# Chunked attention on eight cores: one product for gram and scores, q by tokens, and a new order of the slot

**Profiler page.** One profiled execution on the slowest core, in us unless ns is written; L12 is line 12 of the kernel. 1 busy time (PEld: TensorE's weight loads), 2 busy tenths in 40 slices (PEclk: granted clock), 3 DMA queues, 4 the chain that ended last, 5 costly groups with the idle time before them and its releaser, 6 DMA issues. The chain is left out here.

```text
span 1444.5 us, 72407 instructions; the slowest of 8 cores (1428.1 to 1444.5 us)
## 1 busy us (share of the span) xinstructions
PE 1171.2 (81%) x31168; PEld 764.6 (53%) x31168; DVE 973.2 (67%) x1357; ACT 805.5 (56%) x1187; POOL 686.7 (48%) x566
## 2 busy tenths in 40 slices
PE   2678888888888888988888888886567779877787
PEld 0445565555555555555555555554334456544665
DVE  2256776676766677666766666765678577795776
ACT  0155555555555555655555555554338876498765
POOL 3176666765666766776656776675301000011000
PEclk9789999999999999999999999996758899987999
DMA  9812222222222222222222222113115394751948
GB/s 161 145 38 44 46 47 53 47 44 46 46 49 48 48 47 45 52 51 44 45 46 49 48 48 41 28 30 75 32 61 168 95 288 140 228 172 33 297 125 240
DMA packets 75174, 122.37 MB, mean 85 GB/s; under 512 B 13408, under 2 KB 38000, under 8 KB 74864
## 3 DMA queue, kind: packets, MB, share of 16 engines
q1 hardware_dynamic: 48128, 92.30, 21.2%
q0 software_dynamic: 26736, 25.44, 13.3%
HBM read 117.93 MB, written 41.94 MB: 111 GB/s over the span
## 5 line engine op out<-in xcount | busy, mean ns | idle before, releaser
L809 DVE CAST W<-psW 128x1024 bf16<-128x1024 f32 x160 | 195.0, 1219 | 101.4 <-PE psW L604 99.8
L404 ACT CAST B<-psX 128x1024 bf16<-128x1024 f32 x128 | 129.8, 1014 | 85.8 <-PE psX L572 85.7
L805 DVE TENSOR_TENSOR AI<-A,eye 128x1024 bf16<-128x1024 bf16 x160 | 117.7, 752 | 44.9 <-ACT A L400 43.9
L1072 POOL TENSOR_TENSOR psel<-permT_sb,gmask_sb 128x256 bf16<-128x256 bf16 x32 | 19.8, 620 | 262.5 <-DVE permT_sb L1304 227.6
L488 PE MATMUL psD<-wk_sb,xnf 128*128 128x512 bf16 x512 | 127.0, 393 | 18.6 <-DMA wk_sb<-wkT 12.5
L521 PE MATMUL psD<-xnf,wq_sb 128*128 128x128 bf16 x2048 | 131.5, 223 | 11.9 <-DMA wq_sb<-wqT 5.9
L497 PE MATMUL psD<-wv_sb,xnf 128*128 128x512 bf16 x512 | 130.7, 390 | 11.9 <-DMA wv_sb<-wvT 10.6
L400 ACT CAST A<-psX 128x1024 bf16<-128x1024 f32 x128 | 130.3, 1018 | 16.1 <-PE psX L572 15.8
L547 PE MATMUL psD<-wo_sb,o_fm 128*128 128x512 bf16 x512 | 132.4, 394 | 1.3 <-issue 1.0
L359 POOL TENSOR_TENSOR Ms_sb<-M_sb,b 128x1024 bf16<-128x1024 bf16 x31 | 68.7, 2215 | 132.8 <-DVE M_sb L854 132.8
L521 PEld LDWEIGHTS psD<-xnf,wq_sb 128*128 128x128 bf16 x2048 | 119.4, 100 | 16.8 <-issue 14.1
(11 more groups left out here) (137 smaller groups left out, 2588.4 us busy)
## 6 DMA issues: line engine op xcount, KB each, us to landing
ring<-f1d SPq DMA_DIRECT2D x64, 256.0 KB, 4.2
ring<-f2d SPq DMA_DIRECT2D x64, 256.0 KB, 5.5
out<-ring SPq DMA_DIRECT2D x64, 256.0 KB, 3.9
xy<-x SPq DMA_DIRECT2D x68, 128.0 KB, 2.4
f1d<-f1w POOLq DMA_DIRECT2D x128, 64.0 KB, 2.5
f2d<-f2w POOLq DMA_DIRECT2D x128, 64.0 KB, 2.6
x1d<-x1b SPq DMA_DIRECT2D x64, 128.0 KB, 1.7
xy<-x1d SPq DMA_DIRECT2D x32, 256.0 KB, 3.1
```

The source lines that it names most:

```text
L404: s.copy(B[k][:], psX[:, 0:1024]).then_inc(s_b, 1)
L805: v.tensor_tensor(heads(AI[k][:, :]), heads(A[k][:, :]), by_mask(eye2), ALU.add).then_inc(s_ai, 1)
L809: v.tensor_copy((Wf if k == 5 else W[k % 2])[:], psW[:, 0:1024]).then_inc(s_w, 1)
```

**Timings so far.**

| what | value |
|---|---|
| median of 3 runs | 1451.42 us (1446.77 to 1452.33) |
| profiled execution | 1446.08 us, span 1444.5 us on its slowest core |
| TensorE busy, whole span | 81% |
| TensorE busy from 420 to 840 us | 365.16 of 420 us |
| VectorE, ScalarE, GpSimd busy there | 294.30, 229.99, 287.91 us |
| granted TensorE clock there | 0.99 |
| starts of the k projection in three slots that follow each other | 500.33, 529.59, 559.78 us |
| one group of 32 small matmuls of 64x64 | 0.45 us; 0.35 to 0.4 us from its start to the next group's |
| eight transposes of 128x128 | 0.61 us |
| ScalarE evictions of psX or psY, 128x1024 | 1.01 to 1.04 us |
| VectorE copy of a transposed 128x1024 | 0.68 us |
| VectorE's maximum on kss, 128x16 (L873) | 703 ns on average |

**Reference program.**

```python
q, k, v = proj(Wq), proj(Wk), proj(Wv)             # 16 heads of 64, D = 1024
k = k / jnp.maximum(jnp.linalg.norm(k, axis=-1, keepdims=True), 1e-12)
alpha = sigmoid(alpha_raw) * 0.5; beta = sigmoid(beta_raw) * 2.0

def t_step(M, kv):
    k_t, v_t = kv
    Mk = jnp.einsum('bhde,bhe->bhd', M, k_t)
    return (M - alpha * Mk[..., :, None] * k_t[..., None, :]
              + beta * v_t[..., :, None] * k_t[..., None, :], None)

def chunk_step(M, qkv):                             # C = 64 tokens
    scores = jnp.einsum('bhid,bhjd->bhij', qi, ki) * scale
    attn = softmax(where(mask, -inf, scores))
    chunk_out = attn @ vi + 0.1 * jnp.einsum('bhid,bhde->bhie', qi, M)
    M, _ = jax.lax.scan(t_step, M, (ki, vi))
    return (M, chunk_out)
...
x = x + (outs @ Wo.T)
x = x + ffn(layernorm(x))
```

**Change tried.** The q projection is made with tokens on the partitions, as k and v are: 8 matmuls of 512 columns per half instead of 32 of 128, evicted to q_tm, then transposed on TensorE (q_turn) and copied to q_fm by VectorE. q_fm and ka_fm are two halves of one tile, so that one group of 32 matmuls with 128 columns (k against ka and q) makes gram and scores of chunk i-1 into one PSUM tile, psXY, of which psX and psY are halves; the scores had been made for chunk i-2 in psY. PT is double buffered. ScalarE evicts gram and scores one after the other. The power rounds, factors and projection parts of a slot are put in another order on all engines; factors 3 and 4 of chunk u move towards the next slot, and on GpSimd the mask of PT, ka_fm, the scaling of k and the others change places.

```diff
-            def q_half(i, hf):
+            def q_part(i, hf, lo, hi):
...
-                for oc in range(4 * hf, 4 * hf + 4):
-                    for kc in range(8):
-                        ins = t.matmul((psD0, psD1)[hf][:, (oc % 4) * 128:(oc % 4) * 128 + 128],
-                                       wq_sb[:, kc * 1024 + oc * 128:kc * 1024 + oc * 128 + 128],
-                                       xn_fm[i % 2][:, kc * 128:(kc + 1) * 128],
-                                       start=(kc == 0), stop=(kc == 7))
+                for kc in range(lo, hi):
+                    ins = t.matmul((psD0, psD1)[hf][:, :], xn_fm[i % 2][:, kc * 128:(kc + 1) * 128],
+                                   wq_sb[:, kc * 1024 + hf * 512:kc * 1024 + hf * 512 + 512],
+                                   start=(kc == 0), stop=(kc == 7))
...
+            def q_turn(i):
+                t.wait_ge(s_q, 2 * i + 2)
+                for oc in range(8):
+                    ins = t.transpose(psT1[:, oc * 128:(oc + 1) * 128], q_tm[:, oc * 128:(oc + 1) * 128], ident_bf[:])
+                ins.then_inc(s_tq, 1)
...
-            def gram(j):
+            def gram_and_scores(j):
                 t.wait_ge(s_ka, j + 1)
+                t.wait_ge(s_qfm, j + 1)
                 if j > 0:
                     t.wait_ge(s_b, 4 * (j - 1) + 3)
+                    t.wait_ge(s_lden, j)
...
-                        ins = t.matmul(psX[s * 64:s * 64 + 64, hr * 64:hr * 64 + 64],
-                                       ka_fm[j % 3][r:r + 64, c:c + 64], k_fm[j % 3][r:r + 64, c:c + 64],
+                        ins = t.matmul(psXY[s * 64:s * 64 + 64, hr * 128:hr * 128 + 128], k_fm[j % 3][r:r + 64, c:c + 64],
+                                       kaq_fm[j % 3][:, :].rearrange("p (b x) -> p b x", b=2)[r:r + 64, :, c:c + 64],
                                        start=True, stop=True, tile_position=(r, s * 64))
...
                 if k == 4 and u + 1 < NT:
                     t.wait_ge(s_g, u + 2)
+                    t.wait_ge(s_exp, u + 2)
```

ScalarE, from the third B eviction on:

```diff
                     power_b(u, 3)
                 if i + 2 < NT:
                     ln_steps(i + 2)
+                if solve:
+                    s.wait_ge(s_pden, u + 1)
+                    if u > 0:
+                        s.wait_ge(s_pn, u)
+                    s.activation(rden[:], psY, AF.Ln).then_inc(s_lden, 1)
+                    s.wait_ge(s_lden, u + 1)
+                    s.activation(rden[:], rden[:], AF.Exp, scale=-1.0).then_inc(s_rec, 1)
...
+                if 0 <= j < NT:
+                    s.wait_ge(s_pg, j + 1)
+                    s.copy(heads(g_sb[:, :]), gram_scores[:, :, 0, :]).then_inc(s_g, 1)
+                    s.activation(heads(PT[j % 2][:, :]), gram_scores[:, :, 1, :], AF.Exp, scale=0.125).then_inc(s_exp, 1)
                 if proj:
                     q_half(i, 1)
```

More of the change, by code:

```diff
@@ L173, in phase_a @@
     s_q = sem("s_q")
+    s_tq = sem("s_tq")
+    s_qfm = sem("s_qfm")
     s_sq = sem("s_sq")
@@ L232, in phase_a @@
         xn_fm = [sb(pa, f"xnf{b}", [128, 1024]) for b in range(2)]
-        q_fm = [sb(pa, f"qf{b}", [128, 1024]) for b in range(3)]
+        q_tm = sb(pa, "q_tm", [128, 1024])
+        kaq_fm = [sb(pa, f"kaq{b}", [128, 2048]) for b in range(3)]
         kraw = sb(pa, "kraw", [128, 1024], F32)
@@ L239, in phase_a @@
         k_fm = [sb(pa, f"kf{b}", [128, 1024]) for b in range(3)]
-        ka_fm = [sb(pa, f"ka{b}", [128, 1024]) for b in range(3)]
         v_tm = [sb(pa, f"vt{b}", [128, 1024]) for b in range(3)]
@@ L251, in phase_a @@
         Ms_sb = sb(pa, "Ms_sb", [128, 1024])
-        PT = sb(pa, "PT", [128, 1024])
+        PT = [sb(pa, f"PT{b}", [128, 1024]) for b in range(2)]
         rden = sb(pa, "rden", [128, 1024], F32)
@@ L259, in phase_a @@
         psD1 = ps(pa, "psD1", [128, 512])
-        psX = ps(pa, "psX", [128, 1024])
+        psXY = ps(pa, "psXY", [128, 2048])
         psW = ps(pa, "psW", [128, 1024])
-        psY = ps(pa, "psY", [128, 1024])
+        psX, psY = psXY[:, 0:1024], psXY[:, 1024:2048]
         psT = psD0[:, :].bitcast(BF16)
+        psT1 = psD1[:, :].bitcast(BF16)
+        gram_scores = psXY[:, :].rearrange("p (h b c) -> p h b c", b=2, c=64)
+        ka_fm = [kaq[:, 0:1024] for kaq in kaq_fm]
+        q_fm = [kaq[:, 1024:2048] for kaq in kaq_fm]
         def heads(ap):
@@ L350, in pool @@
             for i in range(0, NT + 3):
-                u, e = i - 2, i - 3
-                cast(u, 0)
+                u, e, j = i - 2, i - 3, i - 1
+                if 0 <= u < NT:
+                    if e >= 0:
+                        g.wait_ge(s_ai, 6 * e + 5)
+                    g.wait_ge(s_exp, u + 1)
+                    g.tensor_tensor(heads(PT[u % 2][:, :]), heads(PT[u % 2][:, :]), by_mask(mj), ALU.mult).then_inc(s_ptm, 1)
+                cast(u, 0)
+                if 0 <= j < NT:
+                    g.wait_ge(s_kfm, j + 1)
+                    g.tensor_tensor(ka_fm[j % 3].rearrange("p (a t) -> p a t", a=8),
+                                    k_fm[j % 3][:, :].rearrange("p (a t) -> p a t", a=8),
+                                    nega[:, :].unsqueeze(2).broadcast_to([128, 8, 128]), ALU.mult).then_inc(s_ka, 1)
                 if i < NT:
@@ L356, in pool @@
                 cast(u, 1)
+                if i < NT:
+                    g.wait_ge(s_rk, 2 * i + 2)
+                    g.tensor_tensor(heads(k_tm[i % 3][:, :]), heads(kraw[:, :]),
+                                    rk[:, :].unsqueeze(2).broadcast_to([128, 16, 64]), ALU.mult).then_inc(s_ktm, 1)
+                cast(u, 2)
                 if 0 <= e < NT - 1:
@@ L362, in pool @@
                                     ALU.mult).then_inc(s_ms, 1)
[L363 to L366, removed]
                 cast(u, 3)
[L368 to L371, removed]
                 cast(u, 4)
[L373 to L376, removed]
                 if 0 <= u < NT:
                     g.wait_ge(s_rec, u + 1)
-                    g.tensor_tensor(Pn[:], PT[:], rden[:], ALU.mult).then_inc(s_pn, 1)
+                    if u > 0:
+                        g.wait_ge(s_po, u)
+                    g.tensor_tensor(Pn[:], PT[u % 2][:], rden[:], ALU.mult).then_inc(s_pn, 1)
+                cast(u, 5)
+                if 0 <= j < NT:
+                    g.wait_ge(s_g, j + 1)
+                    g.tensor_tensor(heads(A[0][:, :]), heads(g_sb[:, :]), by_mask(mlo), ALU.mult).then_inc(s_mask, 1)
                 cast(u, 6)
-                if 0 <= i - 1 < NT:
+                if 0 <= j < NT:
                     g.tensor_tensor(heads(B[0][:, :]), heads(g_sb[:, :]), by_mask(mup), ALU.mult).then_inc(s_mask, 1)
[L383 to L387, removed]
                 cast(u, 7)
@@ L399, in power_a @@
                 s.wait_ge(s_pa, 5 * u + k)
-                s.copy(A[k][:], psX[:, 0:1024]).then_inc(s_a, 1)
+                s.copy(A[k][:], psX).then_inc(s_a, 1)
             def power_b(u, k):
                 s.wait_ge(s_pb, 4 * u + k)
-                s.copy(B[k][:], psX[:, 0:1024]).then_inc(s_b, 1)
+                s.copy(B[k][:], psX).then_inc(s_b, 1)
             def k_half(i, hf):
@@ L415, in q_half, with o_copy @@
                 s.wait_ge(s_pq, 2 * i + hf + 1)
-                s.copy(q_fm[i % 3][:, hf * 512:hf * 512 + 512], (psD0, psD1)[hf][:, :]).then_inc(s_q, 1)
+                if i > 0:
+                    s.wait_ge(s_tq, i)
+                s.copy(q_tm[:, hf * 512:hf * 512 + 512], (psD0, psD1)[hf][:, :]).then_inc(s_q, 1)
             s.wait_ge(s_prep, 2)
             ln_steps(0)
+            def o_copy(e):
+                s.wait_ge(s_po, e + 1)
+                s.copy(o_fm[:, :].rearrange("p (a s c) -> p s a c", a=8, s=2),
+                       psY.rearrange("p (s a c) -> p s a c", s=2, a=8)).then_inc(s_o, 1)
             for i in range(-1, NT + 3):
-                u = i - 2
+                u, e, j = i - 2, i - 3, i - 1
                 proj = 0 <= i < NT
                 solve = 0 <= u < NT
+                if 0 <= e < NT:
+                    o_copy(e)
                 if proj:
@@ L447, in act @@
                     s.activation(rk[:], rk[:], AF.Exp, scale=-0.5).then_inc(s_rk, 1)
+                    v_half(i, 1)
+                if solve:
+                    power_a(u, 3)
+                if proj:
                     q_half(i, 0)
@@ L481, in k_half @@
                         t.wait_ge(s_kfm, i)
+                    if i > 3:
+                        t.wait_ge(s_x1, 2 * (i - 3) - 1)
                 else:
                     if i > 0:
-                        t.wait_ge(s_q, 2 * i)
+                        t.wait_ge(s_qfm, i)
                     if i > 3:
@@ L645, in k_by_h @@
                 ins.then_inc(s_pkh, 1)
[L647 to L657, removed]
             def row_sums(u):
                 t.wait_ge(s_ptm, u + 1)
+                t.wait_ge(s_rhs, u + 1)
                 for hf in range(2):
```

(71 more changed lines are left out.)

69 lines of the change are left out of this document (20 added, 49 removed).

**Effect.** Faster: a run takes 3.6% less time than it did.

The changed kernel takes 1396.55 us (median of 4 runs, 1393.72 to 1399.71) where the kernel before takes 1449.12 us beside it: a ratio of 0.9636 with a 95% interval of 0.9601 to 0.9672. That is 52.6 us, or 3.6%, and far more than the 16 us that were forecast. In the profiled runs nearly all of it lies in the attention phase: the last addition of x1, which ends that phase, begins at 1058.1 us before and at 1011.7 us after on the slowest cores; as a mean of the eight cores it begins 49.8 us sooner, and the spans are 51.5 us shorter. The ratios of this document leave out runs in which the cores of a die had a clearly lower granted clock; of the kernel with q in narrow matmuls two runs remain.

What follows compares the result with a forecast made beforehand. TensorE was taken to bound the attention phase without being full. Per slot, -1.1 - 0.2 + 0.2 + 0.6 = -0.5 us, 16 us over 32 slots, plus a few from POOL's placement: 1433 us, range 1408 to 1454 us.

Steps and rivals of the forecast that it cites:

- Most of the rest has no visible releaser and stays: TensorE's idle of about 3.9 us per attention slot, beyond 1.1 us of real waits: mostly stays, perhaps 0.2 us smaller.
- The even order removes nearly all of 1.1 us of real waits: TensorE's waits for k_by_h, power after gram, gram, Pn and RHS: nearly all of 1.1 us per slot goes.
- a serial stretch on ScalarE gives 0.6 us back: ScalarE operations after b3, about 6 us in order, against about 5 us of other TensorE work: adds 0.6 us per slot.
- TensorE's own work rises by 0.2 us per slot: Attention slot: q projection -0.1, scores -0.4, joint product perhaps +0.15, turning q +0.55 us; about 0.2 us more.
- The slot is 29.7 us: Attention phase in the profiled run before the change: slots were taken as about 29.7 us apart.
- The strongest way to slower: Joint product and both evictions serial on ScalarE, nothing absorbing them: slot +0.5 us net, 1467 us; slower by over 0.5%: 0.14.
- A better placement of GpSimd's operations: POOL's operations, which hold a 128x16 VectorE operation for 0.7 us, placed better: a few us more gain.

**Why the prediction was wrong: the idle time without a releaser did not stay.**

The forecast was 1433 us with a range of 1408 to 1454 us, and the kernel takes 1396.55 us against 1449.12 us, a ratio of 0.9636 (0.9601 to 0.9672). The direction was right and the forecast gain was a third of the measured one.

**The main cause.** TensorE starved less for instructions. Its idle time that no semaphore explains (the profile names no releaser) fell from 2.85 to 0.75 us per slot of about 30 us, 67 us over 32 slots. Waits on other engines took 1.04 us per slot back, 33 us, and TensorE's busy time fell by 0.55 us per slot, 18 us: 67 - 33 + 18 = 52 us, an estimate that takes the 21 slots looked at for all 32; the attention phase got 49.8 us shorter as a mean of the eight cores. All 360 such breaks longer than 0.3 us, in the traces of nine kernels, stood at the end of a packet of 256 instructions and ended 1.15 to 1.67 us after the next packet had landed. Three parts of the change do it together:

- The order. With the new order and the old operations, at the same 834 matmuls per slot, this idle time was 1.95 instead of 2.85 us and the kernel ran at 0.9903 of the time before, 14 us less.
- The wide q projection. With q cut into narrow matmuls again, the new kernel took 15 us more, 1.25 instead of 0.75 us of this idle time per slot. Put into the old order alone, wide q gave only 6 us: 0.53 us less of this idle time per slot and 0.66 us more of waits on other engines.
- The joint product. With gram and scores as two groups, the new kernel took 13 us more, with 1.46 us of this idle time per slot.

From the order alone to the whole change are 39 us; the two parts taken away one at a time make 28. The other 11 us are open: no run separates what the two parts do together from the transposition of q and its layout. The slots of the traces show no such rest (1.18 us for both parts, against 0.55 and 0.75 us one at a time).

**Step by step.**

- *"Most of the rest has no visible releaser and stays, perhaps 0.2 us smaller, because about 9% of TensorE's instructions go."* This is the step that failed, and it is 1.9 us of the slot. The number of instructions was named and its effect taken as proportional. It is not: 9% fewer matmuls and the new order took away 74% of it. 61 of 134 packets came late by over 0.3 us before and 15 of 129 after. A small relief can remove most of the breaks, because there was little to spare: from TensorE's first instruction of one packet until the next was ready some 4.0 us passed (a sum of medians), and TensorE took 4.29 us for a packet in the median before, breaks included, and 4.78 us after.
- *The even order removes nearly all of 1.1 us of real waits, and a serial stretch on ScalarE gives 0.6 us back.* The stretch on ScalarE was right in kind and place: the joint product waited 13.7/21 = 0.65 us per slot for ScalarE's Ln and the fourth power 4.8/21 = 0.23 us for the score eviction, 0.88 us together. But the net was wrong. k_by_h, the product of k with the memory's H, waited for the memory update 0.33 us per slot before (6.9/21) and 0.75 us after (15.7/21), and a wait of 0.38 us of the memory update itself (state_m, for H_sb) came new. Real waits doubled, from 1.00 to 2.04 us. Without the fall in starving, the sum of these terms has no gain; though the two trade with each other, for with all projections narrow the starving rose to 3.31 us and real waits shrank to 1.10 us.
- *TensorE's own work rises by 0.2 us per slot.* Its busy time fell from 26.3 to 25.8 us. But fewer breaks lower it by themselves, by two estimates: at most 0.48 us for groups that read longer when broken (one group of 32 read 0.29+0.35 us in two pieces and 0.45 us whole), and 0.25 us for the granted clock, which fell to 0.5 behind idle stretches of 1.29 to 2.42 us, 28 times on the eight cores before and 3 times after (205 to 800 us). Together that is 0.73 us, so a rise of 0.2 us in the work itself is possible and no run contradicts it.
- *The slot is 29.7 us.* That came from three starts that follow each other. The mean of 21 slots is 30.3 us on that core, as the breaks fall unevenly. It moved the sum little.
- *The strongest way to slower, a serial stretch on ScalarE that costs 0.5 us net.* The stretch is there, at 0.88 us per slot, and real waits as a whole rose by 1.04 us; the starving gave back twice as much.

**GpSimd and VectorE.** A better placement of GpSimd's operations, from which the forecast had a few us more, does not explain the gain. The maximum on kss (128x16) fell from 730 to 175 ns, but the five additions of the identity in a slot rose from 717 to 800 ns, which makes about 0.14 us less of VectorE per slot, and VectorE's busy time per slot went from 21.1 to 21.4 us with the new copy of q. They still meet. In this stretch of the timeline of the kernel after (start, us, engine), the first of two additions takes 2.03 us and the second 0.68 us; the first starts while GpSimd squares k and ends 0.56 us after it. H_sb is updated late, and TensorE waits for it:

```profile
543.01 1.89 POOL L372 TENSOR_TENSOR sq_sb<-kraw 128x1024 f32<-128x1024 f32 x1
543.43 2.63 DVE L825 TENSOR_TENSOR AI<-A,eye 128x1024 bf16<-128x1024 bf16 x2
...
545.99 1.21 DVE L868 TENSOR_TENSOR H_sb<-H_sb,psXY 128x1024 bf16<-128x1024 bf16 x1
...
547.34 0.45 PE L653 MATMUL psXY<-Wf,RHS 64*64 64x64 bf16 x32 [1.16 <-DVE H_sb L868]
```

The other slots show the same. From 205 to 800 us of this trace 20 of the 103 additions of the identity start while GpSimd squares k; none ends before GpSimd does, each ends 0.55 to 0.56 us after it, and they take 1.09 to 2.03 us, where the other 83 take 0.67 to 0.69 us. In the kernel before (core 7) the maximum on kss starts during an operation of GpSimd in 18 of 20 slots, ends 0.03 us after it and takes 0.25 to 2.08 us; the other two take 0.17 us. Not every VectorE operation ends so: the 21 copies to xnf (L883) in the kernel after all start during an operation of GpSimd too, end 0.30 to 0.61 us before it does, and take 0.68 to 0.69 us. Why some wait for GpSimd and others do not was not tried by a run of its own.

**What stays open.** Neither the number of instructions alone nor their spacing alone gives the idle time. At equal order it grew by 0.010 to 0.013 us per added narrow matmul of a projection, and by 0.022 us for those of the split product (0.71 us for 32; up to 0.2 us of it may come from the conditions of that run, as the kernel before took 1459.06 us beside that run and 1450.54 us beside the others), so it is no function of the number alone. At an equal 794 matmuls per slot the place made 14 us: with the 32 matmuls of the fourth factor issued twice the ratio was 0.9840, and with those of the second factor 0.9743. But a model in which a packet of 256 has to last 3.7 us, which was the author's estimate (the medians in the trace of the kernel before add up to 4.0 us), gave 1.0 us for the new order with the old operations, where 1.95 was measured. The transfer of a packet begins 0.12 to 3.97 us after TensorE has started on the packet ahead of it, 1.49 us in the median, and what sets this spread was not found; it limits any such model.

**What to carry to other kernels.**

Where TensorE runs many small matmuls, look at its idle time without a releaser and at the instruction queue together: breaks in the middle of a group, a whole number of packets apart and ending a nearly fixed time after an instruction packet has landed (here 256 instructions and 1.15 to 1.67 us), were starving in all nine kernels here, and none of the semaphores explains them. Then fewer and wider matmuls, and wide projections between the dense groups of small ones, can be worth more than the matmul's own time says: here 64 matmuls of 128 columns per slot in place of 16 wide ones cost 15 us, over 32 slots, and added only 0.2 us of busy time to each slot; in the old order the wide ones gained 6 us. A forecast must ask of idle time without a releaser where it comes from before it lets it stay.

**What the runs showed of the hardware that was not expected.**

- A matmul with its weight load took two of the 256 instructions of a packet at every size that was changed here. By the "instruction" queue in the pages, 1,536 matmuls more through cutting those of 512 columns into 128 (q narrow) made 12 packets more than the 237 of the kernel after, 6,144 more by the same cut (all narrow) made 48, and 1,024 more of 64x64 (second or fourth factor twice, joint product split) made 8. With 834 matmuls in slots of 30.3 us TensorE took a packet every 4.5 us (134 in 600 us, core 7 of the kernel before), and 61 of the 134 came late by over 0.3 us, by 0.8 us in the median.
- At the breaks TensorE resumed 1.40 to 1.49 us after the landing of the packet by the median of each of the nine traces, and 1.15 to 1.67 us after it at all 360. The packet's own transfer took 1.07 us in the median before and 1.00 to 1.11 us in the other eight traces.
- The transfer of a packet began 0 to 238 instructions before the first of its own was due, 152 in the median, in 134 packets of the kernel before (core 7), and 68 to 285, 167 in the median, in 129 packets of the kernel after (core 5).
- The granted clock fell to 0.5 for 3.41 us behind 28 of the 71 idle stretches of 1.29 us or more that the late packets made in the kernel before (eight cores, 205 to 800 us). A q half then took 3.56 us (at 333.39 us on core 7) instead of 1.96 us (at 301.87 us).
- 32 matmuls of 64x64 against 128 columns took 0.45 us from their start to the next group's (556.23 to 556.68 us on core 5 of the kernel after), where 32 with 64 columns took 0.39 and 0.37 us (574.48 to 574.87 to 575.24 us on core 7 of the kernel before): here the doubled columns cost under 0.1 us.
